# An earlier transfer of v's second half, with new orders on three engines, in a fused attention kernel

### Which function is being tuned?

```python
q, k, v = (layernorm(x) @ W for W in (Wq, Wk, Wv))     # 4 x 512 x 1024, 16 heads of 64
for kj, vj in blocks_of_64_keys:
    s = (q @ kj.T) * 64 ** -0.5
    m_new = max(m, s.max(-1)); p = exp(s - m_new); alpha = exp(m - m_new)
    l_new = alpha * l + p.sum(-1)
    o = (alpha * o + p @ vj) / l_new
    m, l = m_new, l_new
x = x + o_of_all_heads @ Wo
```

### Which lines change?

On the queue, the transfer of v's second half is issued after the q copies and in front of the wait for k's lower part. The step lists of ScalarE, VectorE and TensorE are put in another order; no step is added or dropped. Two waits of GpSimd, which hold back its half-sums, name a later event of VectorE each.

```diff
@@ SyncE's queue: pair_of_units @@
                     q_copies(s, 0, qk0_s)
+                if s == 0 and is_turn(i):
+
+                    past(sp, o_ps, pair(i, s))
+                    v_copy(1)
+                if is_pair(p):
                     sp.wait_ge(k_lo_s, p + 1)
                     k_copies(s, 0, qk0_s)
                     if is_pair(p + 1):
                         load_wqk(p + 1)
-                if s == 0 and is_turn(i):
-
-                    past(sp, o_ps, pair(i, s))
-                    v_copy(1)
@@ GpSimd: halves @@
                     if (k, g) == (2, 1):
-                        past(pool, ln_in, n)
+                        past(pool, c_s, n)
                     if (k, g) == (3, 0):
-                        pool.wait_ge(pm_s, n + 1)
+                        pool.wait_ge(dd_s, n + 1)
@@ ScalarE @@
+                exps(2, 0)
                 weighted(0, 0)
-                exps(2, 0)
                 q_hi()
+                logs(1)
                 weighted(0, 1)
-                logs(1)
                 exps(2, 1)
+                weighted(0, 2)
+                weighted(0, 3)
                 k_hi()
-                weighted(0, 2)
                 c_rows(1)
-                weighted(0, 3)
                 last_output()
                 weighted(1, 0)
+                weighted(1, 1)
                 logs(2)
-                weighted(1, 1)
+                v_part()
                 exps(3, 0)
                 weighted(1, 2)
                 exps(3, 1)
                 c_rows(2)
-                v_part()
                 weighted(1, 3)
@@ VectorE @@
+                maxima(2, 0)
                 sums(1, 0)
-                maxima(2, 0)
                 sums(1, 1)
                 running_sums(1)
                 maxima(2, 1)
                 q_lo()
                 log_weights(1)
+                high_parts(1)
                 prefix_maxima(2)
-                high_parts(1)
                 low_parts(1)
                 sums(2, 0)
                 rows(1)
+                differences(2)
+                sums(2, 1)
                 k_lo()
-                sums(2, 1)
-                differences(2)
                 running_sums(2)
                 maxima(3, 0)
                 log_weights(2)
+                high_parts(2)
                 maxima(3, 1)
-                high_parts(2)
                 prefix_maxima(3)
                 low_parts(2)
+                differences(3)
                 rows(2)
-                differences(3)
@@ TensorE @@
                 scores(2, 0)
+                project_q()
                 scoresT(0, 0)
                 scores(2, 1)
+                scoresT(0, 1)
                 add_c(0, 0)
-                project_q()
-                scoresT(0, 1)
+                add_c(0, 1)
+                last_products()
                 scoresT(0, 2)
-                add_c(0, 1)
+                scoresT(0, 3)
                 add_c(0, 2)
-                last_products()
+                add_c(0, 3)
                 project_k()
-                scoresT(0, 3)
                 scores(3, 0)
-                add_c(0, 3)
                 scores(3, 1)
                 scoresT(1, 0)
+                scoresT(1, 1)
                 add_c(1, 0)
-                scoresT(1, 1)
                 add_c(1, 1)
                 project_v()
```

### What did one profiled run look like?

One profiled execution on the slowest core, in us unless ns is written; L12 is line 12 of the kernel. 1 busy time (PEld: TensorE's weight loads), 2 busy tenths in 40 slices (PEclk: granted clock), 3 DMA queues, 4 the chain that ended last, 5 costly groups with the idle time before them and its releaser, 6 DMA issues.

```text
span 715.3 us, 12595 instructions
## 1 busy us (share of the span) xinstructions
PE 648.9 (91%) x2920; PEld 418.5 (59%) x2920; DVE 557.4 (78%) x1447; ACT 512.9 (72%) x1064; POOL 183.6 (26%) x159
## 2 busy tenths in 40 slices
PE   1799937899999999999999999999999989987997
PEld 0699926555655556555565555655655543446996
DVE  7577776887878888888888888888888880476776
ACT  2433314898999999999999999999999993123332
POOL 6050001433323333233332333323333240000000
PEclk9999967999999999999999999999999998998999
DMA  7031005765667665676666766667666640000001
GB/s 224 23 155 53 0 22 147 191 154 150 165 146 205 148 171 161 150 205 147 173 162 151 208 146 169 161 150 207 152 165 168 150 108 0 1 0 1 16 15 29
DMA packets 82500, 88.54 MB, mean 124 GB/s; under 512 B 8496, under 2 KB 53552, under 8 KB 82352
## 3 DMA queue, kind: packets, MB, share of 16 engines
q1 hardware_dynamic: 79824, 87.06, 45.9%
q10 hardware_dynamic: 2656, 1.25, 0.7%
HBM read 17.50 MB, written 4.19 MB: 30 GB/s over the span
## 4 chain that ended last, share of the span: by engine, by line
PE 53%; ACT 15%; SPq 10%; issue 8%; DVE 7%; DMA 6%; ACTq 1%; DVEq 0%
PE psY L973 11%; ACT pT L454 7%; PE psB L916 6%; PE psB L1003 4%; PE psB L1012 4%; PE psA L989 4%; PE psY L916 3%; ACT q_lc L502 3%; DMA v_st<-v_next 3%; PE psA L994 3%; PE psA L1118 3%; PE psM L881 3%; SPq L234 3%; PE psA L881 2%; PE psA L883 2%
## 5 line engine op out<-in xcount | busy, mean ns | idle before, releaser
L350 POOL TENSOR_TENSOR half<-e_sb 128x512 f32<-128x512 f32 x128 | 162.6, 1280 | 380.0 <-ACT e_sb L443 202.0
L443 ACT ACTIVATE e_sb<-psA,dd 128x512 f32<-128x512 f32 x256 | 162.5, 694 | 5.7 <-DVE dd L745 4.9
L741 DVE TENSOR_REDUCE bmax<-psA 128x16 f32<-128x1024 f32 x128 | 155.1, 1211 | 12.0 <-PE psA L994 8.4
L454 ACT ACTIVATE pT<-psB 128x512 f32<-128x512 f32 x256 | 150.9, 596 | 9.4 <-PE psB L1012 5.7
L973 PE MATMUL psY<-pT,v_st 128*64 128x512 f32 x512 | 125.8, 613 | 0.0
L1003 PE MATMUL psB<-q_hh,k_hl 128*128 128x512 f32 x256 | 104.7, 429 | 9.2 <-ACT pT L454 1.2
L1012 PE MATMUL psB<-q_lc,k_hb 81*128 81x512 f32 x256 | 94.9, 411 | 1.7 <-ACT q_lc L502 1.6
L414 ACT ACTIVATE e_sb<-psA 128x512 f32<-128x512 f32 x72 | 42.6, 597 | 74.2 <-PE psA L883 71.7
L733 DVE TENSOR_REDUCE bsum<-half 128x16 f32<-128x512 f32 x128 | 87.2, 681 | 1.6 <-POOL half L350 1.1
L989 PE MATMUL psA<-k_hl,q_hh 128*128 128x512 f32 x256 | 84.0, 409 | 3.4 <-DMA k_hl<-qk_pair 1.7
L502 ACT ACTIVATE q_lc<-oT 17x128 fp32r<-17x128 f32 x256 | 78.7, 307 | 4.2 <-DVE oT L802 0.5
(11 more groups left out here) (126 smaller groups left out, 857.5 us busy)
## 6 DMA issues: line engine op xcount, KB each, us to landing
q_hh<-qk_pair SPq DMA_DIRECT2D x128, 128.0 KB, 2.5
k_hl<-qk_pair SPq DMA_DIRECT2D x128, 128.0 KB, 2.4
w<-w_split SPq DMA_DIRECT2D x33, 256.0 KB, 3.1
q_lc<-qk_pair SPq DMA_DIRECT2D x64, 128.0 KB, 2.4
k_hb<-qk_pair SPq DMA_DIRECT2D x64, 128.0 KB, 2.4
v_st<-v_next SPq DMA_DIRECT2D x32, 256.0 KB, 3.2
wv<-w_split SPq DMA_DIRECT2D x17, 256.0 KB, 2.9
xs_hi<-xT_hi SPq DMA_DIRECT2D x15, 256.0 KB, 2.7
```

The costliest lines, as they stand in the source:

```text
L350: pool.tensor_tensor(half[:, g, :, :], ev[:, :, 0:BLK // 2], ev[:, :, BLK // 2:BLK], ALU.add).then_inc(half_s, 1)
L443: ins = nc.scalar.activation(e_sb[:, g, (q % 2) * S:(q % 2 + 1) * S], psA[:, q, :], ACT.Exp, bias=dd[:, k % 2, q, NBLK - 1:])
L454: nc.scalar.activation(pTs[u_k][:, k, :], psB[k % 2][:, :], ACT.Exp)\
L741: step(V.tensor_reduce(bmax_n[:, g * 2 * NBLK:(g + 1) * 2 * NBLK], psA[:, 2 * g:2 * g + 2, :].rearrange("p t (j k) -> p (t j) k", k=BLK), ...
```

### How fast was the old version?

| | |
|---|---|
| time, median of 3 | 719.71 us (719.27 to 720.36) |
| the profiled execution's own time | 717.08 us |
| its span | 715.3 us |
| busy over the span | TensorE 648.9, VectorE 557.4, ScalarE 512.9, GpSimd 183.6 us |
| busy from 300 to 400 us, inside the loop | TensorE 97.56, VectorE 85.78, ScalarE 94.50, GpSimd 33.00 us |
| one score exponential, one weighted exponential (ScalarE, 128x512) | 694 ns, 596 ns |
| one half-sum (GpSimd, 128x512) | 1280 ns |
| v_st transfer, from issue to landing | 3.2 us median |

### What was predicted before the run?

The prediction took TensorE and ScalarE together to bound the attention loop. Of about 18 us of ScalarE's waits it counted a third, 6 us, as gained, giving 713.5 us, range 703 to 725.

### Faster or slower?

Change in run time: -3.0%.

The kernel takes 697.45 us, median of four runs (693.93 to 701.39), against 719.49 before: a ratio of 0.970, 95% interval 0.964 to 0.976, 22 us faster. The prediction's range began at 703. The profiled execution took 697.11 us, its span 695.4.

A forecast was written before the change was run, and what follows sets the result against it.

The forecast's parts named there:

- The loop is bound by TensorE and ScalarE together: Attention loop, 300 to 400 us: TensorE busy 97.56 us, ScalarE 94.50, each waiting a little for the other.
- The ceiling of 18 us: ScalarE's waits for v, at k_hi and at weighted exponentials: 7.7 us in 200, about 18 over 470 us of loop.
- A third of it would be gained, 6 us: Gain counted from the other waits, better paired products and TensorE's wait for v at the next projection: 6 us.
- better paired products: One of three sources named for the 6 us gain in the loop; no size of its own.
- The estimate for v: At v's copy: 5.5 to 6 us until the transfer lands, ScalarE's list 4.8 us; about 1 us wait may remain.
- The transfer as the visible loss: Transfer of v's second half leaves late on the queue; ScalarE idles 0.73 us at its v copy, 3.6 in 200 us.
- The strongest way to slower: v's wait grows to 1.3 us, delaying score exponentials, 0.6 us more each turn: about 728 us; slower by over 0.2%: 0.28.

The follow-up runs named there:

- the second run: Whole change, but transfer and v's copy at their old places and q's projection behind the first two transposed scores: 723.59 us, ratio 1.008 to the kernel before.

### Why was the prediction wrong?

The forecast was 713.5 us, range 703 to 725; measured were 697.45. The direction was right, the size was not.

**Main cause.** The new orders shortened every pair of units, and ScalarE's wait for v's transfer went besides. The mean distance from one projection of v to the next, between 200 and 505 us, in microseconds:

| kernel | its time | pairs in which v's copy can meet its transfer | the pairs between |
|---|---|---|---|
| before | 718.2 beside these runs, 719.49 beside the change | 15.14 | 14.66 |
| before, with the transfer alone moved up | 713.0 | 14.96 | 14.67 |
| before, with the first unit's fourth transposed score ahead of k's projection | 710.5 | 14.66 | 14.64 |
| the same, with the fourth exponential also ahead of the copies of k and c, and paired scores | 703.2 | 14.47 | 14.44 |
| the whole change | 697.45 | 14.14 | 14.10 |
| the whole change, transfer at its old place | 781.2 | 19.67 | 14.11 |

(The third row also has ScalarE's third weighted exponential ahead of the copy of k and VectorE's part for k two steps later; no run took these apart.) From the first row to the whole change every pair lost 0.56 us, about 17 us over 31 pairs, and the pairs with v's copy 0.44 us more, about 7: an estimate, a little above the 22 us measured, since the first pairs of the loop gained less. The last row shows that the shorter pair comes from the orders and not from the transfer.

With the fourth score early, the queue issues everything behind it 1.6 us sooner, and the wait for v is gone without any move of the transfer: 7.7 us. In the kernel before, the exponential that frees the second bank of transposed scores stood behind 1.27 us of copies of c, and TensorE's next matmul started 0.62 us after the last instead of 0.23, in every pair between 200 and 500 us. With the exponential ahead of the copies and the scores paired, 7.3 us more were gained. These two, without the transfer, make 15 of the 22 us.

**The loop is bound by TensorE and ScalarE together.** Right for the kernel before: ScalarE was idle for 18.4 us of 300 inside the loop. After, it is idle for 5.0, a pair takes 14.11 us instead of 14.89, and the chain of work from 300 to 331 us runs through TensorE alone.

**The ceiling of 18 us.** Exceeded, by little: 22 us came. It took three of ScalarE's waits from 200 us of the loop (7.7 us) and stretched them to 470. From 130 to 590 us those three sum to 20.2 us, and a fourth, at q's copy, which was left out, to 2.5. That such a sum comes near the gain is in part luck, since these waits did not cost their length: 11.4 us of them taken away gave 5 us, and 64.4 us of them cost 84.

**A third of it would be gained, 6 us.** This is the step that failed. The third had no row under it: I assumed that v's copy, moved forward, would still wait about 1 us, and put no price on the orders themselves beyond "better paired products". Measured, the copy doesn't wait at all between 300 and 500 us, which is worth about 7 us, and the orders took 0.56 us from every pair, about 17. The estimate for v set the last transposed score, the issues and the flight (5.5 to 6 us) against ScalarE's 4.8 us up to the copy. ScalarE's 4.8 us were right (306.57, the queue's start, to 311.35). Of the other side, the three issues took 1.8 us as estimated; the fourth, of 0.4 us, was that of the weight load, which no longer stands in front of the transfer; and v's transfers were down after 2.7 us in the median and not 3.2 to 3.8. The copy starts 2.97 us after its transfer's issue (308.38 to 311.35): just enough. The other waits should have been counted per step of the new lists, which the diff shows in full.

**The transfer as the visible loss.** Half right. The wait for v did cost 0.48 us in every second pair, and where the earlier score alone took it away, 7.7 us were gained. But moving the transfer is not what gains them: moved alone, it took the 11.4 us of wait for v away and gave 5 us (713.0); 10 us came back as ScalarE's wait for the first transposed score, 3.6 to 13.8 us, and TensorE waited 4.6 us for k's copies, which leave 0.64 us later. Added to the orders that gave 703.2 us it changed nothing, 703.0.

**The strongest way to slower**, v's wait growing and holding up the exponentials behind it, did not happen in the change, but the mechanism is real: with the new lists and the transfer put back late the kernel took 781.2 us, with 64.4 us of such waits. With the transfer and v's copy at their old places and q's projection moved behind the first two transposed scores, the other new orders gave 723.6 us: TensorE then waited 29.3 us for the exponential behind v's copy. So with v's copy forward the early transfer is needed. That the new lists need v's copy forward fits the second run, but its loss may come from the shift of q's projection as well.

**What stays open.** From the orders that gave 703.2 us to the whole change (697.45) 5.7 us remain. The intervals of the two just overlap, but the pairs do not: 14.42 to 14.56 us against 14.09 to 14.24. This last third of a microsecond belongs to the rest of the lists, the first half above all, with v's copy forward, and to GpSimd's later waits, by elimination; no run took these apart. That the score exponentials now stand ahead of the first weighted one, where ScalarE waited 8.6 us in the kernel of 703.2 us, fits, and is argued only.

### What carries over to other kernels?

When two engines are both nearly full and feed each other through two banks, look at what stands in the other engine's list in front of the instruction that frees a bank: with 1.27 us of unrelated copies there, and the scores not paired, a pass took 0.2 us more, and the wait table showed it only as idle time of weight loads, not of matmuls. The distance between two recurring instructions, pass by pass, shows a loss that wait tables hide, and which passes have it. A transfer in an ordered queue can be brought forward by an earlier release of what stands in front of it, as well as by a place further up. And a move that gains little alone can be what permits a gainful order, so test the parts both taken alone and taken out. The length of a wait is not its price: here it was more than the gain in one run and less than the loss in another.

### What did the runs show of the hardware that was not expected?

A wait of ScalarE cost more than its length. With the new lists and the late transfer, a pair in which ScalarE waited 4.52 us for v took 20.19 us instead of 14.11. TensorE stood idle for 3.77 us in front of its next score, and the granted clock fell to half (columns as above: TensorE, its weight loads, VectorE, ScalarE, GpSimd, then the clock):

```profile
306.00:311.00 5.00, 5.00 (x25) 2.77 (x23) 4.29 (x11) 2.83 (x7) 0.00 (x0) 1.00 0.69 168
311.00:315.00 4.00, 0.46 (x4) 0.00 (x0) 0.53 (x4) 1.57 (x3) 0.00 (x0) 0.82 0.97 246
315.00:320.40 5.40, 5.17 (x12) 4.12 (x13) 2.81 (x5) 4.91 (x11) 2.63 (x3) 0.50 0.08 19
320.40:325.00 4.60, 4.60 (x20) 2.47 (x20) 4.07 (x10) 3.73 (x8) 2.04 (x2) 1.00 0.00 0
```

From 315.0 to 320.4 us the clock is 0.50, that is 1.2 GHz, and twelve matmuls start about 0.43 us apart instead of 0.23: some 2.4 us more in that turn, on top of the wait. The Trainium skill ("TensorE: Matmul & The Clock Gate", Part 1) has the array at half clock after idleness and at full clock after sustained work; this trace agrees, with 0.50 behind the 3.77 us of idle time and 1.00 from 320.4 us on.

The difference of block maxima, 28 columns on VectorE, took 0.18 to 0.19 us when GpSimd was still, and 1.22 us when a half-sum began beside it (305.54 us on VectorE, 305.44 on GpSimd, in the kernel before). It lasted until that half-sum ended, within 0.1 us, in each of the 32 pairs of the kernel before. In the kernel after, where it starts later beside the half-sum, it is shorter by as much:

```profile
306.95 1.30 POOL L351 TENSOR_TENSOR half<-e_sb 128x512 f32<-128x512 f32 x1 [1.68 <-ACT e_sb L444]
```

```profile
307.38 0.92 DVE L762 TENSOR_TENSOR dd<-st,dd 128x28 f32<-128x28 f32 x1
```

Both end at about 308.3 us. VectorE's sum over a half took 0.69 us beside the next half-sum (306.75 us, kernel before) and 0.69 without one (309.03): it is not held. The mean of the difference fell from 670 to 538 ns with the change. VectorE was not the bound: with only the orders that gave 703.2 us it was busier than before (280.11 against 256.44 us from 200 to 500 us), and that kernel was 15 us faster.
